# Two graph-attention layers on one core: the first group of each layer by eight plain block products in place of seven, the sums of weights one stage later, and the projected bias by one matmul

### What does this kernel compute?

```python
qkv = (x @ Wqkv + bqkv).reshape(b, n, 3, h, dh)
q, k, v = transpose(qkv, (2, 0, 3, 1, 4))
mask = adj + eye(n) > 0
scores = where(mask, einsum('bhnd,bhmd->bhnm', q, k) / sqrt(dh), finfo.min)
y = einsum('bhnm,bhmd->bhnd', softmax(scores), v)
x = layernorm(x + (y @ Wproj + bproj))
```

### What was edited?

- The rounds of group 0 and of group 16, the first of each layer, are made by eight plain block products: `plain_product` takes both token halves at once, so a matmul has 512 columns, 24 in a round. Queries go to one PSUM bank, keys to another, and `save_plain` brings them out on ScalarE with the bias. No sums of weights or of x are needed for these groups, and no side or difference adds.
- The sums of weights (S1 to S4) are split later: for the first layer while group 0 is multiplied, for the second in stages 15 and 16. GpSimd's sums overwrite raw blocks, so for the second layer the raw blocks are loaded a second time (`load_pair` once for the plain blocks, once for the sums). A21, a block that only the plain rounds use, takes the place of S3 in the split weights until then.
- The bias: VectorE multiplies the four row blocks of the raw projection weights with the bias and adds them up in place (`mix_bias`), and TensorE sums over the partitions with one matmul by a matrix of ones, at the end of the rounds for the second layer's bias, and in slot 1 for the first layer's. The first projection weights are split in slot 0, in two halves.
- The loads of group 1 are issued earlier, and the first weights of layer 1 at the beginning of stage 1 instead of ahead of stage 0.

```diff
+def plain(group):
+    return group % STAGES == 0
...
+    if plain(group - 1):
+
+        return T2, T3, T1, T4, B11, B21, B22, B12
...
-EARLY = {(STAGES - 1, 0): ((3, PLAIN),)}
-LATE = {(STAGES - 2, 0): ((0, PLAIN),), (STAGES - 2, 1): ((0, SUMMED), (1, PLAIN)),
-        (STAGES - 2, 2): ((1, SUMMED), (2, PLAIN)), (STAGES - 1, 0): ((2, SUMMED), (3, SUMMED))}
+LATE_V = {(STAGES - 1, 0): (0, 1)}
+LATE = {(STAGES - 2, 2): ((0, PLAIN),), (STAGES - 2, 3): ((1, PLAIN),), (STAGES - 1, 1): ((2, PLAIN), (3, PLAIN)),
+        (STAGES - 1, 2): ((0, SUMMED),), (STAGES - 1, 3): ((1, SUMMED), (2, SUMMED)), (STAGES, 2): ((3, SUMMED),)}
...
 # TensorE
+            def plain_product(r, kh, m):
+                group, j = r // PAIRS, r % PAIRS
+                e = ((A11, A12), (A21, A22))[m][kh]
+                pe.wait_ge(w_lo_done, w_count(group // STAGES, j, e))
...
+                    elif group or j >= 2:
+                        pe.wait_ge(plain_saved, 2 * plain_rounds(r) - (0 if group else 2))
+                tokens = slice(B11, B12 + 1, B12 - B11) if kh == 0 else slice(B21, B22 + 1, B22 - B21)
+                for kk in range(2):
+                    for i, (w, xs) in enumerate(((wqk_hi, x_hi), (wqk_hi, x_lo), (wqk_lo, x_hi))):
+                        last = nc.tensor.matmul(plain_banks(r)[m], w[:, PLACE.get(e, e), kk, P * j:P * (j + 1)],
+                                                xs[:, tokens, kk, :], start=(kh == 0 and kk == 0 and i == 0),
+                                                stop=(kh == 1 and kk == 1 and i == 2), skip_group_check=True)
...
-            def mix_bias(layer, bank, raw):
-                for kt in range(KT):
-                    last = nc.tensor.matmul(bank, bias_v_wide[:, layer, kt, :], raw[:, kt, :],
-                                            start=(kt == 0), stop=(kt == KT - 1))
-                last.then_inc(bias_mixed, 1)
+            def mix_bias(layer, mixed, bank, summed):
+                pe.wait_ge(mix_done, KT * (mixed + 1))
+                nc.tensor.matmul(bank, ones[:], summed, start=True, stop=True).then_inc(bias_mixed, 1)
...
             for r in range(PAIRS):
-                for e in range(PRODUCTS):
-                    product(r, e)
-            pe.wait_ge(wide_done, 2)
-            pe.wait_ge(mixed_raw_loaded, 16)
-            pe.wait_ge(v_saved, PAIRS)
-            mix_bias(1, att[:, 3, :], proj_raw_second)
-            pe.wait_ge(proj_raw_loaded, 16)
-            pe.wait_ge(side_done, PAIRS)
-            mix_bias(0, acc[:, 3, :], w_raw)
+                for kh in range(2):
+                    for m in range(2):
+                        plain_product(r, kh, m)
+            pe.wait_ge(plain_saved, 2 * (PAIRS - 1))
+            mix_bias(1, 0, acc[:, 0, :], proj_raw_second[:, 0, :])
...
 # ScalarE, before the first slot
+            for j in range(BLK):
+                split_pair(0, j, PLAIN)
+            for v in range(2):
+                save_values(v)
             act.wait_ge(bias_qkv_loaded, 32)
             for r in range(PAIRS):
+                for m in range(2):
+                    save_plain(r, m)
                 if r == 0:
+                    for v in (2, 3):
+                        save_values(v)
+                    split_x(1, (T2, T3, T1, T4))
+                if r < 3:
+                    split_pair(0, r, SUMMED)
+            split_x(1, (B11, B21, B22, B12))
+            split_pair(0, 3, SUMMED)
...
 # VectorE
+            def mix_bias(layer, mixed, raw):
+                for kt in range(KT):
+                    scale = bias_qkv[:, layer, 8 + kt:9 + kt]
+                    if kt == 0:
+                        nc.vector.tensor_scalar(raw[:, 0, :], raw[:, 0, :], scale, None, ALU.mult).then_inc(mix_done, 1)
+                    else:
+                        dve.wait_ge(mix_done, KT * mixed + kt)
+                        nc.vector.scalar_tensor_tensor(raw[:, 0, :], raw[:, kt, :], scale, raw[:, 0, :], ALU.mult,
+                                                       ALU.add).then_inc(mix_done, 1)
...
+                if pair == 0:
+                    for half in range(2):
+                        split_proj(0, half, half + 1)
+                    dve.wait_ge(pw_lo_done, 2)
+                    mix_bias(0, 1, w_raw)
+                if pair == 1:
+                    finish_bias(0, 1, acc[:, 2, :])
...
 # GpSimd
-            for j in range(BLK):
-                sum_pair(0, j, (S1, S3, S2, S4))
-            sum_x(1)
-            split_x(1, X_ORDER)
+            for j in (0, 1):
+                sum_pair(0, j)
+            split_x(1, (T2, T3, T1, T4))
+            sum_pair(0, 2)
+            split_x(1, (B11, B21, B22, B12))
+            sum_pair(0, 3)
...
+                for j in {(STAGES - 1, 2): (0,), (STAGES - 1, 3): (1, 2), (STAGES, 2): (3,)}.get((k, p), ()):
+                    sum_pair(1, j)
```

More of the change, by code:

```diff
@@ L62 @@
[L62 to L73, removed]
+LAYER_ROUNDS = BLK * STAGES
@@ new lines, in plain, with x_order, x_count @@
+def plain(group):
+    return group % STAGES == 0
+def x_order(group):
+    if group == 0:
+        return B11, B12, B21, B22
+    if plain(group):
+        return B11, B21, B22, B12
+    if plain(group - 1):
+        return T2, T3, T1, T4, B11, B21, B22, B12
+    return B11, B21, T2, T3, T1, B22, T4, B12
+X_COUNT = {}
+for _group in range(2 * STAGES):
+    for _e in x_order(_group):
+        X_COUNT[_group, _e] = len(X_COUNT) + 1
+def x_count(group, e=None):
+    return X_COUNT[group, x_order(group)[-1] if e is None else e]
@@ L161, in build @@
         v_raw_loaded = [sem(f"v_raw_loaded{half}") for half in range(2)]
-        proj_raw_loaded = sem("proj_raw_loaded")
+        proj_raw_loaded = [sem(f"proj_raw_loaded{half}") for half in range(2)]
         mixed_raw_loaded = sem("mixed_raw_loaded")
@@ L269, in weight_source, with pair_raw_count, plain_banks @@
                 return w_sum[:, j % 2]
-            return raw_block(layer, j, *{A11: (0, 0), A12: (0, 1), A22: (1, 1), S2: (0, 0), S3: (1, 0), S4: (0, 1)}[e])
+            return raw_block(layer, j, *{A11: (0, 0), A12: (0, 1), A21: (1, 0), A22: (1, 1),
+                                         S2: (0, 0), S3: (1, 0), S4: (0, 1)}[e])
+        def pair_raw_count(j, blocks):
+            return 128 * (j // 2 + 1 + (2 if blocks is SUMMED else 0))
+        def plain_banks(r):
+            first = 2 * (r % 2) if r < BLK else 0
+            return acc[:, first, :], acc[:, first + 1, :]
         def x_source(e):
@@ L421, in product @@
                 group, j = r // PAIRS, r % PAIRS
-                layer = int(group >= STAGES)
-                if group in (0, STAGES):
-                    pe.wait_ge(w_lo_done, SPLIT_COUNT[layer, j, e])
+                s = chained(r)
+                if plain(group - 1):
+                    pe.wait_ge(w_lo_done, w_count(group // STAGES, j, e))
                 if j == 0:
@@ L460, in product @@
                 last.then_inc({A12: side_ready, S3: diff_ready, A22: diff_ready}.get(e, chain_ready), 1)
+            def plain_product(r, kh, m):
+                group, j = r // PAIRS, r % PAIRS
+                e = ((A11, A12), (A21, A22))[m][kh]
+                pe.wait_ge(w_lo_done, w_count(group // STAGES, j, e))
+                if j == 0:
+                    for block_of_x in ((B11, B12), (B21, B22))[kh]:
+                        pe.wait_ge(x_lo_done, x_count(group, block_of_x))
+                if kh == 0 and m == 0:
+                    if group and j == 0:
+                        pe.wait_ge(chain_saved, 4 * chained(r))
+                        pe.wait_ge(diff_done, 2 * chained(r))
+                    elif group or j >= 2:
[6 more added lines that the diff above has]
+                                                stop=(kh == 1 and kk == 1 and i == 2), skip_group_check=True)
+                if kh == 1:
+                    last.then_inc(plain_ready, 1)
+                elif m == 1:
+                    last.then_inc(plain_half, 1)
             def values(v, half):
@@ L475, in values @@
                     pe.wait_ge(v_saved, v)
+                if half == 0 and v == PAIRS + 2:
+                    pe.wait_ge(bias_out_done, 2)
                 bank = first_v_bank(v) if v < PAIRS else acc[:, 2, :]
@@ L496, in scores @@
                     rounds = PAIRS * (k + 1)
-                    pe.wait_ge(chain_saved, 4 * rounds)
-                    pe.wait_ge(side_done, rounds)
-                    pe.wait_ge(diff_done, 2 * rounds)
+                    if plain(k):
+                        pe.wait_ge(plain_saved, 2 * plain_rounds(rounds))
+                    else:
+                        pe.wait_ge(chain_saved, 4 * chained(rounds))
+                        pe.wait_ge(side_done, chained(rounds))
+                        pe.wait_ge(diff_done, 2 * chained(rounds))
                 for blk in range(BLK):
@@ L596, in slot @@
                         values(group + within[0], half)
+                elif plain(k + 1):
+                    plain_product(r, 0, 0)
```

(107 more changed lines are left out.)

305 lines of the change are left out of this document (147 added, 158 removed).

### Where does the old version spend its time?

The page is one execution under the profiler, slowest core; times in us unless marked ns, Lnnn a source line. Parts: engine busy times, 40 slices in busy tenths (PEclk is TensorE's granted clock), DMA queues, the critical chain, the costliest instruction groups (busy, mean ns, idle before and its releaser), DMA issues.

```text
span 1830.2 us, 59063 instructions
## 1 busy us (share of the span) xinstructions
PE 1769.6 (97%) x25872; PEld 1539.8 (84%) x25872; DVE 1484.3 (81%) x2005; ACT 921.1 (50%) x1727; POOL 849.7 (46%) x799
## 2 busy tenths in 40 slices
PE   5899999999999999999899999999999999999996
PEld 4688888888888888888778888888888888888885
DVE  6588887888878888878978888888878888888887
ACT  5455454555545555545545555554555554445532
POOL 3455344555344455435633545543545553445511
PEclk9999999999999999999999999999999999999999
DMA  7321222221222221123312222212222212222111
GB/s 151 93 54 37 65 70 61 65 65 37 64 66 60 70 61 49 53 65 71 87 60 65 59 71 59 59 43 65 65 66 59 66 37 65 65 65 60 43 47 42
DMA packets 115279, 114.47 MB, mean 63 GB/s; under 512 B 7760, under 2 KB 79440, under 8 KB 115024
## 3 DMA queue, kind: packets, MB, share of 16 engines
q1 hardware_dynamic: 114384, 109.65, 23.9%
q10 hardware_dynamic: 640, 1.05, 0.3%
HBM read 77.12 MB, written 33.55 MB: 60 GB/s over the span
## 4 chain that ended last, share of the span: by engine, by line
PE 91%; DVE 4%; ACT 2%; issue 1%; DMA 1%; SPq 1%; POOL 0%; POOLq 0%; DVEq 0%; ACTq 0%
PE acc L457 36%; PE acc L479 20%; PE acc L559 19%; PE att L521 6%; PE att L508 5%; PE att L538 5%; DVE wqk_lo L877 1%; DMA x_in<-in_x 1%; DVE probs L913 0%; DVE x_res L947 0%; SPq L325 0%; DVE x_lo L870 0%; ACT x_hi L699 0%; DVE stats L950 0%; ACT probsT L734 0%
## 5 line engine op out<-in xcount | busy, mean ns | idle before, releaser
L457 PE MATMUL acc<-x_hi,wqk_hi 128*128 128x256 f32 x1792 | 542.9, 303 | 21.6 <-DVE wqk_lo L877 7.9
L457 PE MATMUL acc<-x_lo,wqk_hi 128*128 128x256 f32 x1792 | 509.3, 284 | 0.0
L457 PE MATMUL acc<-x_hi,wqk_lo 128*128 128x256 f32 x1792 | 505.6, 282 | 0.9 <-issue 0.9
L1088 POOL TENSOR_TENSOR var_eps<-mean_var,epsilon 128x1 f32<-128x1 f32 x128 | 24.5, 192 | 917.6 <-DVE mean_var L953 917.6
L715 ACT ACTIVATE partial<-acc,bias_qkv 128x256 f32<-128x256 f32 x384 | 181.4, 472 | 526.7 <-PE acc L457 525.7
L457 PEld LDWEIGHTS acc<-x_hi,wqk_hi 128*128 128x128 f32 x1792 | 340.8, 190 | 54.4 <-issue 13.8
L457 PEld LDWEIGHTS acc<-x_lo,wqk_hi 128*128 128x128 f32 x1792 | 340.8, 190 | 10.3
L457 PEld LDWEIGHTS acc<-x_hi,wqk_lo 128*128 128x128 f32 x1792 | 341.5, 191 | 0.0
L947 DVE TENSOR_TENSOR x_res<-acc,x_res 128x512 f32<-128x512 f32 x128 | 88.4, 691 | 191.3 <-PE acc L559 190.7
L729 ACT ACTIVATE v_rows<-acc 64x256 f32<-64x256 f32 x496 | 187.3, 378 | 104.8 <-PE acc L479 100.5
L921 DVE TENSOR_TENSOR probs<-probs,row_max 128x1024 f32<-128x1024 f32 x128 | 212.6, 1661 | 4.4
(11 more groups left out here) (92 smaller groups left out, 3143.4 us busy)
## 6 DMA issues: line engine op xcount, KB each, us to landing
x_res<-in_x SPq DMA_DIRECT2D x64, 256.0 KB, 2.8
hidden<-x_res SPq DMA_DIRECT2D x64, 256.0 KB, 2.2
x_in<-hidden SPq DMA_DIRECT2D x64, 256.0 KB, 5.1
x_res<-hidden SPq DMA_DIRECT2D x64, 256.0 KB, 2.7
out<-x_res SPq DMA_DIRECT2D x64, 256.0 KB, 2.3
x_in<-in_x SPq DMA_DIRECT2D x60, 256.0 KB, 5.0
w_raw<-in_L_gnn_Wqkv SPq DMA_DIRECT2D x16, 128.0 KB, 5.9
w_raw<-in_L_gnn_Wproj SPq DMA_DIRECT2D x2, 1024.0 KB, 5.5
```

What stands on the lines that cost most here:

```text
L457: last = nc.tensor.matmul(bank, w[:, e, kk, P * j:P * (j + 1)], xs[:, e, kk, :], start=(e in (A11, A12, S3) and kk == 0 and i == 0), stop= ...
```

### How long did it take before?

| what | before |
|---|---|
| time, median of 3 (lowest to highest) | 1830.59 us (1827.86 to 1833.53) |
| the profiled execution: its time, its span | 1832.19 us, 1830.2 us |
| busy, share of the span: TensorE, VectorE, ScalarE, GpSimd | 97%, 81%, 50%, 46% |
| TensorE busy in 0 to 20, 20 to 40, 40 to 60, 60 to 80, 80 to 100 us | 8.55, 12.81, 16.71, 17.48, 16.36 us |
| granted TensorE clock in these five stretches | 1.00, 0.83, 1.00, 0.91, 0.91 |
| TensorE busy in 860 to 880, 880 to 900, 900 to 920, 920 to 940 us | 17.14, 18.95, 15.59, 17.67 us |
| granted TensorE clock in these four stretches | 1.00, 0.91, 1.00, 0.83 |
| TensorE busy in 180 to 780 us | 600.00 us |
| first scores of slots 0, 1 and 2 begin at | 70.07, 80.38, 99.37 us |

### Did it help?

The edit hardly moved the run time (+0.15%).

| | before | after |
|---|---|---|
| time, median of 19 (lowest to highest) | 1828.96 us (1827.27 to 1835.12) | 1832.42 us (1831.19 to 1834.69) |
| after to before | | 1.0015, 95% interval 1.0008 to 1.0022 |
| the profiled execution: time, span | 1832.19 us, 1830.2 us | 1831.19 us, 1829.4 us |

The change makes the kernel a little slower, by 0.15%, or 2.7 us of 1829. The profiled execution of after is the fastest of its 19, that of before 3.2 us above its median, so the two traces show -0.8 us where the medians show +3.5. Lengths of stages can be compared in them to a few us, the end only by the times.

The account below looks back on a forecast made before the run. The prediction took TensorE, busy for 97% of the span, to bound the kernel, with gains only where it stands still. Its sum was 1830.6 - 10.5 (start) - 2 (change of layer) = 1818 us, range 1808 to 1829.

Parts of the forecast that it names:

- 10.5 us gained at the start: Start of the kernel: the forecast's term for waits saved before the second slot's transposes, put at 8 to 12 us.
- 2 us at the change of layer: Change of layer: moving the splits frees some of TensorE's 7.0 us wait for residual sums, less 2.5 us for plain rounds.
- the plain rounds run from 25 to 48 us: Start: plain rounds of some 5.6 us each end at about 48 us, against 60 before, with one short bias matmul left.
- The second slot's transposes at 76 to 80 us: Start, second slot: transposes expected at 76 to 80 us against 88.1 before, 8 to 12 us gained.
- GpSimd's sums, which stand behind its splits of x, return the gain: First slot: GpSimd's last weight sums, about 1.1 us each, follow its x splits; ScalarE and VectorE wait, returning much of 20 us.
- the load of group 2's x: Second slot of the kernel before: VectorE waits for a late load of x, and TensorE loses 3.64 us behind it.
- The price of the plain rounds: Change of layer: eight products where seven stood cost 0.6 us a round, 2.5 us in all, in an otherwise full stream.
- The way to the other side: Change of layer: GpSimd's sums, ScalarE's splits and second loads line up, hold TensorE 20 us longer, ending at 1838 us.

### Why was the prediction wrong?

Forecast were 1818 us, 0.7% faster, from 10.5 us gained at the start and 2 us at the change of layer; measured was 0.15% slower, 1832.42 us against 1828.96. **The main cause is the change of layer.** With the plain group in the first layer alone the kernel ran at 0.998 of the time before; with the second layer's as well it ran at 1.0015. So the second half of the change costs 6.4 us, where the first half alone had won 3.7 (1.8 to 5.5). Of the 15.2 us between forecast and measurement, 8.4 lie at the change of layer and 6.8 at the start. What holds TensorE at the change of layer is mostly the work on the sums of weights: without the sums, their second loads and their splits the time was 0.9938 of before, 14 us lower than with them. How much of the 14 us the later place costs is not measured, since the kernel before does such sums and splits too, a stage earlier.

The granted clock, which the forecast left out, goes with the loss. Over whole runs it was 0.988 to 0.991 in the changed kernel and 0.988 to 0.994 in the 33 runs of the kernel before for which it is on record. Runs of before at 0.994 took 1827.3 to 1829.5 us, at 0.990 and 0.991 1832.6 to 1834.3 us; at these two values the changed kernel took 1831.2 to 1833.1 us, and the kernel with the first layer alone 1826.3 to 1828.1 us. So at an equal clock the changed kernel is no slower than before, and still some 4 us slower than with the first layer alone. In the traces, from 860 to 980 us, the clock falls to 0.50 behind four stalls after, behind two before, and behind one with the first layer alone. That the new stalls bring the lower clock of the whole run is likely from this and not shown by a run of its own.

- That the plain rounds run from 25 to 48 us, and one short bias product remains. Right: 96 matmuls in 22.41 us, 5.6 us a round as worked out, and one bias product of 1.02 us before the first scores. These started at 48.4 us instead of 70.1.
- "The second slot's transposes at 76 to 80 us, 8 to 12 us gained". They came at 80.08 us, 8.0 us early. This term of the sum, 10.5 us, was mis-sized by 6.8 us: the first layer alone brought 3.7 us (1.8 to 5.5). The forecast stopped at the transposes; in the trace the lead shrank by 2.6 us more up to the next slot's scores, where the first layer's bias product (1.13 us) and a wait of 0.9 us in front of it now stand.
- That GpSimd's sums, which stand behind its splits of x, return the gain. The wait was there, 5.50 us (with 0.7 to 0.8 us a sum, not 1.1), but it was not what held the start. With the sums put first and nothing else changed the time came to 1.0004 of before instead of 1.0015, because TensorE then waited 11.0 us instead of 7.4 for VectorE. The main holder was the load of group 2's x, which the forecast knew only as a wait of the kernel before: it stands in the queue behind the projection weights, and these behind the last split of the sums. With that load alone issued earlier the kernel ran at 0.9968, and with the sums first as well at 0.9960.
- "2 us gained" at the change of layer. This is the step that failed, in sign: the second half of the change cost 6.4 us. The price of the plain rounds was right: six matmuls of 512 columns take 1.41 us where six of 256 take 0.71, so 24 take 5.6 us against 5.0 us for 42, 2.7 us for four rounds (2.5 forecast). But moving the splits a stage later freed nothing on the whole: the slots at the end of stage 14 got 5.1 us shorter, but slot 1 of stage 15 grew by 3.5 us, and its slots 2 and 3 with slot 0 of stage 16 grew from 54.6 to 60.8 us. There the sums, the splits of the sums and the sums of the next x come together in engines that take their work in order. In one slot ScalarE stood for 4.2 us for the values that TensorE formed last, VectorE for 6.8 us behind it, and TensorE then 4.9 us for a residual sum. With ScalarE's splits put ahead of those values the last two waits were gone, and the kernel ran at 0.9969 of the time before. The forecast saw that the splits would leave one place and did not follow what they would meet at the other.
- The way to the other side that the forecast named, a line of GpSimd's sums, ScalarE's splits and second loads at the change of layer, is what happened in its first two parts, at 4.5 us against the trace before, 7.0 us against that with the first layer alone and 6.4 us by the times, instead of 20. The second loads themselves were not waited for: from 860 to 980 us no wait of GpSimd, ScalarE or VectorE after ends with a load. No run left them out alone.

### What carries over to other kernels?

Before counting a saved wait as gain, follow the next two or three things in the order of each engine and of the load queue: a lead of 21.6 us at the first scores was 5.5 us two slots later, and 7.5 of the 16 us lost were had back by moving one load up in its queue. Count with a stall also the lower clock that may stand behind it: here behind four stalls of TensorE at the change of layer, by estimate 6 us in all. Work that moves to a later stage meets that stage's own work; look at which engine takes both, and what stands in its order behind a result that comes last in the slot. And when a fix brings little, look for the wait that grew: the sums put first shortened one wait from 5.5 to 3.8 us and lengthened the next from 7.4 to 11.0.

### What did the runs show of the hardware?

Some of VectorE's operations with two operands in SBUF, the core's on-chip memory, took up to three times as long here while GpSimd worked. Timelines of VectorE and then of GpSimd, after:

```profile
911.62 1.22 DVE L1086 TENSOR_TENSOR probs<-probs,row_inv 128x1024 f32<-128x1024 f32 x1
...
924.86 1.22 DVE L1079 TENSOR_REDUCE row_sum<-probs 128x16 f32<-128x1024 f32 x1 [0.47 <-ACT probs L884]
...
929.80 2.21 DVE L1086 TENSOR_TENSOR probs<-probs,row_inv 128x1024 f32<-128x1024 f32 x1
...
934.60 3.27 DVE L1028 TENSOR_TENSOR wqk_lo<-w_raw,wqk_hi 128x256 fp32r<-128x256 f32 x3
...
959.16 1.09 DVE L1028 TENSOR_TENSOR wqk_lo<-w_raw,wqk_hi 128x256 fp32r<-128x256 f32 x3
...
919.70 0.19 POOL L1241 TENSOR_TENSOR var_eps<-mean_var,epsilon 128x1 f32<-128x1 f32 x1 [16.10 <-DVE mean_var L1105]
...
924.18 0.80 POOL L1264 TENSOR_TENSOR w_raw<-w_sum,w_raw 128x256 f32<-128x256 f32 x1
...
930.86 6.39 POOL L1281 TENSOR_TENSOR x_lo<-x_in,x_hi 128x512 fp32r<-128x512 f32 x4
...
963.32 0.19 POOL L1241 TENSOR_TENSOR var_eps<-mean_var,epsilon 128x1 f32<-128x1 f32 x1 [10.15 <-DVE mean_var L1105]
```

At 911.62 us GpSimd has nothing to do, and the scaling of the probabilities takes 1.22 us; at 929.80 us, beside GpSimd's sums and splits of x, it takes 2.21 us. Three splits take 3.27 us beside GpSimd at 934.60 us, and 1.09 us at 959.16 us, where GpSimd stands. The sum over a row at 924.86 us, with one input, takes its 1.22 us beside GpSimd all the same, as it does at 906.22 us with GpSimd idle. So GpSimd's late work cost VectorE some 3 us between 929 and 938 us without one wait being recorded: 1.0 us for the scaling and 2.2 us for three splits. The Trainium skill, "SBUF — State Buffer", section "Who interferes with whom", says that a VectorE instruction with two inputs in SBUF contends with a GpSimd instruction that reads SBUF, and that one with at most one such input does not, outside the modes in which VectorE uses both of its port pairs. These rows agree. One input alone is not enough, though: the scaling of 512 residual values a row by a mean and a factor, a TENSOR_SCALAR, took 0.54 us at 905.01 us with GpSimd idle and 0.96 us at 943.35 us beside it; in which mode it ran no row shows.
